# Local attention of a two-layer transformer stage: head pairs in two score regions, or single heads in three PSUM slots with the rotary products on GpSimd and DMA transposes

## The diff under test

- Scores are kept one head at a time, in three PSUM slots of two banks. A slot holds the scores of a head, then its turned weights, and beside them its output of 65 columns. Banks 6 and 7 take the products of q, k, v and of the output in turn, in a fixed sequence.
- TensorE's order is the same for every head: turn the weights of head g, two matmuls of a product (a list says which), scores of head g + 2, two more of that product, weights times v of head g. The products of q, k and v run three tiles ahead, the output product two tiles behind.
- v gets a 65th column of ones for each head, which gives the sum of the exponentials; ScalarE no longer accumulates it, and copies the 65 columns out of PSUM.
- VectorE copies the turned weights of every head; ScalarE copies q and k out of PSUM; the rotary products and the division by the sum go to GpSimd.
- q, k and the attention output are turned by DMA transposes in place of TensorE and ScalarE (the output of the last tile stays on TensorE).
- GpSimd's last two loads of the first feed-forward weights wait for the division of the last tile.

The diff is cut; functions that it removes stand in the kernel above.

```diff
+def _fills():
+    fill = {}
+    for n in range(NT):
+        if n + 3 < NT:
+            for h in range(6):
+                fill[n, h] = ("qkv"[h // 2], n + 3, 4 * (h % 2))
+        if 2 <= n < 14:
+            fill[n, 6], fill[n, 7] = ("wo0", n - 2, 0), ("wo1", n - 2, 0)
+    fill[14, 2], fill[14, 3] = ("wo0", 12, 0), ("wo1", 12, 0)
+    fill[14, 6], fill[14, 7] = ("wo0", 13, 0), ("wo1", 13, 0)
+    fill[15, 6], fill[15, 7] = ("wo0", 14, 0), ("wo1", 14, 0)
+    return fill
+
+
+FILL = _fills()
+GSEQ = ([("q", 2), ("k", 2), ("v", 2)]
+        + [FILL[n, h][:2] for n in range(NT) for h in range(8)
+           if (n, h) in FILL and FILL[n, h][2] == 0]
+        + [("ot", NT - 1), ("wo0", NT - 1), ("wo1", NT - 1)])
...
+                self.VR = asb("VR", [128, RING, HEADS, DH + 1], BF16)
+                self.QZ = asb("QZ", [128, 3, HEADS, 128], BF16)
+                self.PRB = asb("PRB", [128, 3, 640], BF16)
+                self.PTB = asb("PTB", [128, 3, 640], BF16)
...
-            def slot(self, hp):
-                return 1536 if hp == 3 else 0
...
+            def score(self, g):
+                o = 1024 * (g % 3)
+                return self.PS[:, o:o + 640]
+
+            def turned(self, g):
+                o = 1024 * (g % 3)
+                return self.PS[:, o:o + 320].bitcast(BF16)
+
+            def ohead(self, g):
+                o = 1024 * (g % 3) + 640
+                return self.PS[:, o:o + DH + 1]
+
+            def product(self, *name):
+                if name[0] in "qkv" and name[1] < 2:
+                    return self.bank(3 * name[1] + "qkv".index(name[0]))
+                return self.bank(6 + GSEQ.index(name) % 2)
...
+        def taken(e, l, kind, n):
+            if kind in ("q", "k"):
+                e.wait_ge(act_done.sem, act_done.at("qc", l, n, "qk".index(kind)))
+            elif kind == "v":
+                e.wait_ge(act_done.sem, act_done.at("vr", l, n))
+            elif kind == "ot":
+                e.wait_ge(act_done.sem, act_done.at("of", l, n))
+            else:
+                e.wait_ge(dve_done.sem, dve_done.at("ya", l, n, int(kind[2])))
+
+        def product_free_pe(pe, l, *name):
+            if name in GSEQ and GSEQ.index(name) >= 2:
+                taken(pe, l, *GSEQ[GSEQ.index(name) - 2])
...
+        def score_pe(pe, l, g):
+            R = A[l]
+            n, h = g // 8, g % 8
+            ch = window(n)
+            if h == 0:
+                pe.wait_ge(qk_in[l][n % 2], 32 * (n // 2 + 1))
+            if g >= 3:
+                pe.wait_ge(act_done.sem, act_done.at("oc", l, g - 3))
+            elif g == 2:
+                pe.wait_ge(act_done.sem, act_done.at("vr", l, 1))
+            else:
+                pe.wait_ge(act_done.sem, act_done.at("qc", l, g, 1 - g))
...
+        def ptr_pe(pe, l, g):
+            R = A[l]
+            pe.wait_ge(act_done.sem, act_done.at("ex", l, g))
+            for kk in range(len(window(g // 8))):
+                i = pe.transpose(R.turned(g)[:, kk * 128:kk * 128 + 128],
+                                 R.PRB[:, g % 3, kk * 128:kk * 128 + 128], cbf("ident"))
+            i.then_inc(pe_done.sem, pe_done.tick("tp", l, g))
+
+        def pv_pe(pe, l, g):
+            R = A[l]
+            ch = window(g // 8)
+            pe.wait_ge(dve_done.sem, dve_done.at("pt", l, g))
+            for kk in range(len(ch)):
+                i = pe.matmul(R.ohead(g), R.PTB[:, g % 3, kk * 128:kk * 128 + 128],
+                              R.VR[:, ch[kk][0], g % 8, :],
+                              start=(kk == 0), stop=(kk == len(ch) - 1))
+            i.then_inc(pe_done.sem, pe_done.tick("pv", l, g))
...
+            score_pe(pe, l, 0)
+            score_pe(pe, l, 1)
+            for g in range(8 * NT):
+                ptr_pe(pe, l, g)
+                fill_pe(pe, l, g, 0)
+                if g + 2 < 8 * NT:
+                    score_pe(pe, l, g + 2)
+                elif g + 1 == 8 * NT:
                     zt_pe(pe, l, 0, 0)
-                ptr_pe(pe, l, n, 3, 1)
-            pv_pe(pe, l, NT - 1, 3)
+                fill_pe(pe, l, g, 1)
+                pv_pe(pe, l, g)
...
+        def max_v(v, l, g):
+            R = A[l]
+            v.wait_ge(pe_done.sem, pe_done.at("s", l, g))
+            if g >= 4:
+                v.wait_ge(act_done.sem, act_done.at("ex", l, g - 4))
+            v.reduce_max(R.MX[:, g % 4:g % 4 + 1],
+                         R.score(g)[:, 0:128 * len(window(g // 8))],
                          axis=AX.X, negate=True
...
+                         ).then_inc(dve_done.sem, dve_done.tick("nb", l, g))
+
+        def pt_v(v, l, g):
+            R = A[l]
+            nk = 128 * len(window(g // 8))
+            v.wait_ge(pe_done.sem, pe_done.at("tp", l, g))
+            if g >= 3:
+                v.wait_ge(pe_done.sem, pe_done.at("pv", l, g - 3))
+            v.tensor_copy(R.PTB[:, g % 3, 0:nk], R.turned(g)[:, 0:nk]
+                          ).then_inc(dve_done.sem, dve_done.tick("pt", l, g))
+
+        def rc_v(v, l, n):
+            R = A[l]
+            v.wait_ge(act_done.sem, act_done.at("oc", l, 8 * n + 7))
             if n >= 2:
-                v.wait_ge(dve_done.sem, dve_done.at("on", l, n - 2))
-            v.reciprocal(R.RC[:, n % 2, :], R.SM[:, n % 2, :]
+                v.wait_ge(pool_done.sem, pool_done.at("on", l, n - 2))
+            v.reciprocal(R.RC[:, n % 2, :].unsqueeze(2), R.OS[:, n % 2, :, DH:DH + 1]
                          ).then_inc(dve_done.sem, dve_done.tick("rc", l, n))
...
+            for n in range(3):
                 ss_v(v, l, n)
...
+            max_v(v, l, 0)
+            max_v(v, l, 1)
+            for g in range(8 * NT):
+                n, h = g // 8, g % 8
+                pt_v(v, l, g)
+                if h == 0:
+                    if 3 <= n < NT - 1:
+                        ya_v(v, l, n - 3, 1)
+                    elif n == NT - 1:
+                        ya_v(v, l, NT - 3, 1)
+                elif h == 1 and n:
+                    rc_v(v, l, n - 1)
+                elif h == 2 and n >= NT - 2:
+                    zs_v(v, l, 0, n + 2 - NT, (0,))
+                elif h == 3 and n == NT - 2:
+                    ya_v(v, l, NT - 4, 0)
+                elif h == 4 and n >= NT - 2:
+                    if n == NT - 2:
+                        ya_v(v, l, NT - 4, 1)
+                    zs_v(v, l, 0, n + 2 - NT, (1,))
+                elif h == 5 and n + 3 < NT:
+                    ss_v(v, l, n + 3)
+                elif h == 6 and n >= NT - 2:
                     zn_v(v, l, 0, n + 2 - NT)
...
+                elif h == 7 and n >= 2:
+                    ya_v(v, l, n - 2 if n < NT - 2 else n - 1, 0)
+                if g + 2 < 8 * NT:
+                    max_v(v, l, g + 2)
...
+        def qc_s(s, l, n, w):
+            R = A[l]
+            ws = slice(512 * w, 512 * w + 512)
             s.wait_ge(pe_done.sem, pe_done.at("g" + "qkv"[w], l, n))
             if l and n == 0 and w == 0:
                 s.wait_ge(pe_done.sem, pe_done.at("w2", 0, NF - 1, 3, 1))
             if n and w == 0:
                 s.wait_ge(dve_done.sem, dve_done.at("sr", l, n - 1))
-            s.activation(R.SQ[:, 512 * w:512 * w + 512], R.qkv(n, w), AF.Square
+            s.activation(R.SQ[:, ws], R.product("qkv"[w], n), AF.Square
                          ).then_inc(act_done.sem, act_done.tick("sq", l, n, w))
+            if n >= 2:
+                s.wait_ge(pool_done.sem, pool_done.at("ka", l, n - 2, w))
+            s.activation(R.QC[:, n % 2, ws], R.product("qkv"[w], n), AF.Copy
+                         ).then_inc(act_done.sem, act_done.tick("qc", l, n, w))
 
         def vr_s2(s, l, n):
             R = A[l]
             s.wait_ge(pe_done.sem, pe_done.at("gv", l, n))
-            s.activation(R.VR[:, n % RING, :], R.qkv(n, 2), AF.Copy
+            if n >= RING:
+                s.wait_ge(pe_done.sem, pe_done.at("pv", l, 8 * (n - RING + 4) + 7))
+            s.activation(R.VR[:, n % RING, :, 0:DH],
+                         R.product("v", n).rearrange("p (h d) -> p h d", h=HEADS), AF.Copy
                          ).then_inc(act_done.sem, act_done.tick("vr", l, n))
...
+        def ex_s(s, l, g):
+            R = A[l]
+            nk = 128 * len(window(g // 8))
+            s.wait_ge(dve_done.sem, dve_done.at("nb", l, g))
+            if g >= 3:
+                s.wait_ge(pe_done.sem, pe_done.at("tp", l, g - 3))
+            s.activation(R.PRB[:, g % 3, 0:nk], R.score(g)[:, 0:nk],
+                         AF.Exp, bias=R.MX[:, g % 4:g % 4 + 1]
+                         ).then_inc(act_done.sem, act_done.tick("ex", l, g))
...
+        def oc_s(s, l, g):
+            R = A[l]
+            n, h = g // 8, g % 8
+            s.wait_ge(pe_done.sem, pe_done.at("pv", l, g))
+            if n >= 2 and h == 0:
+                s.wait_ge(pool_done.sem, pool_done.at("on", l, n - 2))
+            s.activation(R.OS[:, n % 2, h, :], R.ohead(g), AF.Copy
```

(158 more changed lines are left out.)

425 lines of the change are left out of this document (80 added, 345 removed).

## The computation

```python
def _layer(x, wqkv, qs, ksc, wo, lg, lb, w1, b1, w2, b2):
    h = shift_token(x)                      # second half of the features: one token back
    q, k, v = jnp.split(h @ wqkv, 3, axis=-1)
    ...                                     # to 8 heads of 64
    q = l2norm(q) * qs
    k = l2norm(k) * ksc
    q, k = rotary_xpos(q, k)
    o = local_attention(q, k, v)            # windows of 512 keys back, softmax
    x = x + o @ wo
    h = layernorm(shift_token(x))
    a, g = jnp.split(h @ w1 + b1, 2, axis=-1)
    return x + (a * gelu(g)) @ w2 + b2
```

## Where the time went without the edit

| | before |
|---|---|
| time, median of 3 runs | 2085.28 us (2084.43 to 2085.99) |
| time of the profiled execution | 2090.06 us |
| span of its slowest core | 2088.5 us |
| TensorE busy | 1740.8 us (83%) |
| VectorE busy | 1084.9 us (52%) |
| ScalarE busy | 937.3 us (45%) |
| GpSimd busy | 408.2 us (20%) |

### Profiler output for the unedited kernel

One profiled execution on the slowest core, in us unless ns is written; L12 is line 12 of the kernel. 1 busy time (PEld: TensorE's weight loads), 2 busy tenths in 40 slices (PEclk: granted clock), 3 DMA queues, 4 the chain that ended last, 5 costly groups with the idle time before them and its releaser, 6 DMA issues.

```text
span 2088.5 us, 32058 instructions; the slowest of 8 cores (2080.2 to 2088.5 us)
## 1 busy us (share of the span) xinstructions
PE 1740.8 (83%) x10168; PEld 856.3 (41%) x10168; DVE 1084.9 (52%) x1576; ACT 937.3 (45%) x1751; POOL 408.2 (20%) x428
## 2 busy tenths in 40 slices
PE   3757778757787767999999997877776999999997
PEld 1323233323444444444444443444444444444443
DVE  6989788844666664222223113566666242333423
ACT  6787887644666652121222212566664222222210
POOL 2211111324332211010101014332320102020302
PEclk9878778766899988999999998999996999999999
DMA  9401212574656474530212077465555912130301
GB/s 192 85 21 36 81 41 76 108 192 91 142 104 134 79 155 92 98 121 1 92 30 79 33 119 132 88 124 119 106 107 117 177 56 91 31 112 7 101 25 61
DMA packets 115576, 190.75 MB, mean 91 GB/s; under 512 B 39890, under 2 KB 60882, under 8 KB 115412
## 3 DMA queue, kind: packets, MB, share of 16 engines
q1 hardware_dynamic: 77332, 129.35, 20.9%
q0 software_dynamic: 38080, 59.35, 19.5%
HBM read 193.48 MB, written 46.15 MB: 115 GB/s over the span
## 4 chain that ended last, share of the span: by engine, by line
PE 62%; DVE 16%; ACT 9%; issue 8%; DMA 2%; DVEq 1%; POOL 0%; ACTq 0%; SPq 0%; POOLq 0%
PE bg_l L734 15%; PE by_l L763 15%; PE ba_l L734 14%; PE psa_l L506 7%; PE psa_l L628 3%; PE psa_l L551 3%; DVE MX_l L1033 2%; ACT PRB_l L1419 2%; DVE SS_l L1019 2%; DMA YT_l<-ya 1%; DVE AA L930 1%; DVE BS L777 1%; ACT PTB_l L1431 1%; PE psa_l L573 1%; DVE PP L861 1%
## 5 line engine op out<-in xcount | busy, mean ns | idle before, releaser
L1167 DVE SCALAR_TENSOR_TENSOR HACT_l<-ba_l,SMW,GE_l 128x512 bf16<-128x512 f32 x168 | 126.2, 751 | 422.4 <-PE ba_l L734 401.4
L734 PE MATMUL bg_l<-HB_l,W1G_l 128*128 128x512 bf16 x1408 | 334.4, 381 | 0.0
L1520 ACT ACTIVATE GE_l<-bg_l,SMW 128x512 bf16<-128x512 f32 (+1 forms) x176 | 120.9, 687 | 449.8 <-PE bg_l L734 416.5
L734 PE MATMUL ba_l<-HB_l,W1G_l 128*128 128x512 bf16 x1344 | 317.5, 379 | 0.0
L763 PE MATMUL by_l<-W2P_l,HACT_l 128*128 128x512 bf16 x1408 | 307.3, 379 | 0.0
L506 PE MATMUL psa_l<-WQKV_l,HQ_l 128*128 128x512 bf16 x768 | 212.9, 430 | 4.8 <-DVE WR L807 3.7
L734 PEld LDWEIGHTS bg_l<-HB_l,W1G_l 128*128 128x128 bf16 x1408 | 137.8, 98 | 168.6 <-issue 4.3
L1033 DVE TENSOR_REDUCE MX_l<-psa_l 128x2 f32<-128x1280 f32 (+4 forms) x128 | 169.2, 1322 | 70.6 <-PE psa_l L556 39.4
L763 PEld LDWEIGHTS by_l<-W2P_l,HACT_l 128*128 128x128 bf16 x1408 | 136.8, 98 | 163.7
L1419 ACT ACTIVATE PRB_l<-psa_l,MX_l 128x640 bf16<-128x640 f32 (+4 forms) x256 | 183.8, 726 | 40.6 <-DVE MX_l L1033 36.4
L1779 POOL TENSOR_TENSOR YS_l<-YS_l,B2B_l 128x1024 f32<-128x1024 f32 x32 | 75.2, 2349 | 631.0 <-DMA YS_l<-yb 631.0
(11 more groups left out here) (155 smaller groups left out, 2390.9 us busy)
## 6 DMA issues: line engine op xcount, KB each, us to landing
W1G_l<-w1i POOLq DMA_DIRECT2D x10, 2048.0 KB, 20.0
YR_l<-ya SPq DMA_DIRECT2D x32, 512.0 KB, 4.3
yb<-YR_l SPq DMA_DIRECT2D x32, 512.0 KB, 2.8
YL_l<-yb SPq DMA_DIRECT2D x64, 256.0 KB, 5.7
YS_l<-yb SPq DMA_DIRECT2D x32, 512.0 KB, 3.5
W2P_l<-w2p POOLq DMA_DIRECT2D x10, 1024.0 KB, 33.7
YT_l<-ya POOLq DMA_DIRECT2D x64, 128.0 KB, 5.1
ya<-YS_l SPq DMA_DIRECT2D x16, 512.0 KB, 3.4
```

What stands on the lines that cost most here:

```text
L734: i = pe.matmul(bank[:], R.W1G[j // 4][:, kc, s_ % 8 * 128: s_ % 8 * 128 + 128], R.HB[:, kc, :], start=(kc == 0), stop=(kc == CH - 1))
L1167: v.scalar_tensor_tensor(R.HACT[pr, j, :], (R.BG if last else R.BA)[jp][pr, :], smw(f"b1i{l}")[pr, 2 * j:2 * j + 1], R.GE[pr, jp, :], ALU. ...
L1520: s.activation(R.GE[po, jp, :], R.BG[jp][pi, :], AF.Gelu, bias=smw(f"b1i{l}")[pi, bc:bc + 1]).then_inc(act_done.sem, act_done.tick("gelu", ...
```

## Forecast, written ahead of the run

Waits between engines were taken to bound the attention; 112 us gained there, less a start longer by 5 to 8 us a layer and 0 to 5 us for later loads, made some 95 us less: 1988 us, range 1925 to 2045.

## On the chip

New time over old: 0.970, so faster.

| | before | after |
|---|---|---|
| time, median | 2085.6 us (4 runs, 2084.43 to 2085.99) | 2022.74 us (4 runs, 2021.12 to 2026.09) |
| ratio to before, 95% interval | | 0.970 (0.9688 to 0.9712) |
| time of the profiled execution | 2090.06 us | 2021.34 us |
| spans of its eight cores | 2080.2 to 2088.5 us | 2002.0 to 2019.8 us |

A forecast was written before the change was run, and what follows sets the result against it.

The forecast's parts named there:

- the sum: Whole kernel: 112 us gained in both layers' attention, less a longer start and later weight load, some 95 us less.
- no engine bounded the attention, waits did: Attention of both layers: over 320 us no engine is full, TensorE busiest at 242.7 us, so waits between engines bound it.
- GpSimd and VectorE would each stay under 15 us a tile: Attention, full tile of 8 heads: GpSimd 13 us; VectorE 13 us and about 1 us of gaps.
- a tile would take 16.5 us: Attention of both layers: each of a layer's 16 tiles would take 16.5 us after the change.
- the transposes behind the weight loads: Attention: DMA transposes queued behind weight loads might take over 20 us a tile, named as a way to a slower kernel.
- its unlikely slower case: GpSimd beside VectorE, or DMA transposes, slow the attention; at 22 us a tile about 2160 us; chance of slower 0.07.
- 320/16 = 20 us a tile: Attention before the change: mean time of a tile over the 320 us stretch, from which the gain was counted.
- the forecast 112: Attention: going from 20 to 16.5 us a tile gains 56 us a layer, 112 us in both.
- a chain of 4.5 us a head in three slots: Attention: a head takes near 4.5 us from its scores to the copy of its output, in three slots.
- taking the rotary products off VectorE: Attention: rotary products go to GpSimd at 7.6 us a tile, part of evening the engines' loads.
- The longer start: Start of each layer's attention: first tile's rotary products on GpSimd, then a DMA transpose, cost 5 to 8 us a layer.
- The later load of the last feed-forward weights: The last feed-forward weights are loaded later, at a cost of 0 to 5 us.

## Afterwards

### Why the kernel became faster, and less than the sum said

**The main cause.** The 62.9 us (2085.6 to 2022.74 us) come from the new arrangement of the attention as a whole: single heads in three PSUM slots, each with room of its own for the turned weights, scores two heads ahead, and q, k and the output turned by DMA. The new split of work is not needed for most of it: with VectorE and ScalarE loaded nearly as before the change, but in this arrangement, the kernel kept a ratio of 0.9774, three quarters of the gain (0.970). The look-ahead is needed: with the scores one head ahead and nothing else changed it took 2367.04 us. Before, TensorE waited 37.5 us in one layer's attention for ScalarE to empty the one bank of turned weights; afterwards it doesn't.

What the slots and what the DMA transposes contribute is not separated. Every kernel that was run in the new arrangement keeps the transposes, which free the banks that the third slot needs. Before, in 200 us (ten tiles), turning q, k and the output took 10.0 us of TensorE and 23.8 us of ScalarE, that is 1.0 and 2.4 us a tile, beside a gain of 2.7 us a tile as a mean over the attention of both layers. In the kernel with the old split ScalarE's share was filled again with other work; TensorE's share, and the waits around it, may be a large part of the gain.

**That no engine bounded the attention, waits did: right.** On core 2, from the first score of the first layer's attention to its last output product, TensorE was busy 256.2 of 338.6 us before; afterwards the same stretch takes 292.1 us, with VectorE at 204.5 us of work in place of 215.9. Of the 46.5 us, 20.5 were TensorE's idle time and 26.0 its busy time. It does not hold for every kernel of the new kind: with the feed-forward weight loads taken out of the attention, TensorE was busy 37.6 of 40 us in the middle of it (600 to 640 us), at a granted clock of 1.00.

**That GpSimd and VectorE would each stay under 15 us a tile: right.** As a mean of all tiles GpSimd has 182.2/16 = 11.4 us, its product of 128 x 512 takes 1271 ns, and VectorE has 204.5/16 = 12.8 us. In the middle of the attention, 11 tiles of 8 heads in 200 us, they have 10.3 and 13.7 us a tile.

**That a tile would take 16.5 us, with nothing in the sum for other transfers: wrong, and the step that failed.** The stretches give (292.1 + 295.7)/32 = 18.4 us a tile. With the feed-forward weight loads taken out of the attention, the same program gives (264.9 + 266.1)/32 = 16.6 us (its whole time is 2064.0 us, as the feed-forward part then waits for the weights). The forecast named the transposes behind the weight loads as a danger, but priced them only for its unlikely slower case; the sum put them at nothing. That missing term is 292.1 + 295.7 - 264.9 - 266.1 = 56.8 us in both layers.

**How near the forecast came is in part luck, twice.** First, the sum started from 320/16 = 20 us a tile, and the stretch before is longer: 336.5/16 = 21.0 us as a mean of both layers. By that, 16.6 us would have given 142 us and not the forecast 112; the missing 56.8 us then leave the measured 85.2 us. One error hid half of the other. Second, 16.5 us was reasoned for a full tile, from a chain of 4.5 us a head in three slots. Without the loads, ten tiles in the middle of the attention (from the division of one output to that of the tenth after it, 531.6 to 680.0 us) take 14.8 us each, and the last two 18.8 and 21.2 us: 16.6 us is a mean of both. With the loads the ten take 17.1 us each, and before the change 20.3 us.

**How the missing term acts.** The weight loads stood in the attention of both kernels; new beside them are the transposes. A load of 2048 KB is issued, a store of 512 KB behind it lands after 16.4 us (the median of such stores is 5.1 us, and 2.6 us before), SyncE's queue waits for it, and the transpose of the attention output goes out only then. TensorE waited 43.2 us for that output in both layers, and 18.7 us for k. When the load of the next residual tile, for which the queue waits, was issued behind the transposes, the queue's waits for stores fell from 200.8 to 11.9 us, but the attention by 16.5 us only in both layers, and the whole time not clear of noise: a transpose of the output then took up to 20.5 us to land, in place of 5.6. The Trainium skill, "DMA: Bandwidth & Descriptors", section "Queues, rings and completion order", has each DMA engine take turns between the queue rows with work, a packet at a time; the 16.4 us of a store in another queue than the load agree with sharing.

The extra transposes also fill the engines: in one layer's attention the hardware queue moved 30.49 MB in place of 22.32, and its packets took 48.6% of 292.1 us in place of 23.2% of 338.6, 142 in place of 79 us. That is 0.13 MB per us for what was added, against 0.28 for what was there. These are times of packets that share the engines with the loads; without the loads, 30.47 MB took 47.8% of 265 us, 127 us, which makes 0.17 MB per us for what was added. "Advanced Engine Details and Errata" of the Trainium skill, section "X-Bar Transpose (TRN2)", calls such transposes as fast as regular DMAs; in these traces what was added, mostly transposes, cost more packet time per byte by either figure, about twice as much beside the loads, and the measurement decides.

**That taking the rotary products off VectorE belongs to the gain: not as the kernel stands.** With them back on VectorE it took 2026.57 us (ratio 0.9698), no measurable difference. TensorE's wait for the transposed output fell from 43.2 to 1.8 us, and its wait for VectorE's copies of turned weights rose from 29.1 to 67.8 us. That the slower VectorE gives the transposes time fits this, but was not tested by itself. Without the weight loads the same step costs 42.9 us (2064.0 to 2106.92 us, one execution of each; the attention of both layers is 45.4 us longer).

**The longer start and the later last loads.** A start longer by 5 to 8 us a layer was forecast. The first layer's first score came 5.1 us later, and the passage from the first attention to the second layer's first score took 7.8 us more. The later load of the last feed-forward weights (0 to 5 us) cost nothing: the next stage never waited for it.

**The total.** 1988 us was forecast with a range of 1925 to 2045 us; 2022.74 us lies in it, 35 us above the likeliest case. Most of that, 26.8 us, is the attention, which gained 85.2 and not 112 us. The rest is the metric: core 2 gained 73.1 us and the slowest core 68.7 us (2088.5 to 2019.8), as the cores now differ by 17.8 us in place of 8.3 us, and the median gained 62.9 us, as the profiled execution of the kernel before was 4.5 us above its median and that of the kernel after 1.4 us below.

### What to carry to other kernels

When transposes go from TensorE to the DMA engines, add a term for the other traffic on them, and look for every transfer in the same queue that waits for another to land. Price an offload twice, with the new limit and without it: here the same move was worth 43 us or nothing. Before counting instructions, count how many heads are in flight: computing scores one head ahead in place of two cost 344 us.

### What the runs showed of the hardware

- A VectorE operation of 128 x 16 elements in SBUF took 174/175/818 ns (lowest, median, highest) before and 174/419/3598 ns with the rotary products on GpSimd; with them on VectorE again its median was 175 ns, and its highest 5166 ns. The copies of turned weights out of PSUM took 487 to 489 ns on average in all three. In the kernel after little waited for the small operation (3.9 us in all).
- The issue of a transpose of the attention output takes 1.2 us of SyncE's queue in the kernel after (median; 2.3 us at most, core 2). With the load of the residual tile issued behind the transposes its median was 1.9 us and its highest 6.7 us on the same core; those above 5 us in the first layer began within 6 us of the issue of a weight load.
